# A fused attention and expert kernel: one stored k, split per item by GpSimd, with smaller transposes and a new item order

## The chip, the cores and the metric

The kernel runs on one core of a Trainium2 chip. The metric is the device time of one execution in microseconds (us); lower is better. The engines are TensorE (PE; its weight loads are listed as PEld), VectorE (DVE), ScalarE (ACT), GpSimd (POOL) and SyncE (SP), which here only issues DMAs.

## The reference, cut to what matters

```python
x = x + tanh(g_xattn) * attention(layernorm(x), ctx)   # x: 8 x 512 x 256, ctx: 8 x 1601 x 128
x = x + tanh(g_ffn)   * experts(layernorm(x))          # 2 layers, top 2 of 6 experts + 2 shared

# attention: 16 heads of depth 16
q, k, v    = heads(x @ Wq + bq), heads(x @ Wk + bk), heads(x @ Wv + bv)
y          = softmax(causal(q k^T / 4)) v
qc, kc, vc = heads(x @ Wcq + bcq), heads(ctx @ Wck + bck), heads(ctx @ Wcv + bcv)
y         += softmax(qc kc^T / 4) vc
out        = y @ Wp + bp
```

## The kernel before, in words

The kernel is a row of stages. `stage_project` goes over the 8 batches: PE computes q, k and v in 23 outputs per batch (six PSUM banks in turn), DVE and ACT drain them, SP writes them to DRAM. A number is held as a high part that fp32r represents and a low remainder; products are made of such parts. ACT drains the high part of each k output, DVE its low part (line 393), and `write` stores both to `k_parts`, two arrays of 2113 columns per row. Near its end the stage already fetches the first item's k and q on ACT's queue (`First.load_rows`), and GpSimd makes the first item's query parts.

`stage_attend` goes over 32 items (a batch and four heads). The two halves of the partitions hold two heads each. In each half K has rows 0-15, 16-31 and 32-47 (`KPART`: high, low, high) and ones below; Q has its own parts beside them, so that one fp32r matmul over 64 rows sums the products. K and Q have three buffers each. Per item there are:

- 40 MAX events ("M"): two matmuls (32 times line 880 for the context, 8 times line 868 for self) and a DVE maximum (lines 800, 797), through two PSUM buffers `R`. An item's MAX events run one item ahead.
- 2 SHIFT events ("H"): a transpose of the maxima (line 938), DVE lines 814 and 816, and four small DMAs on SP (`shift_rows`, line 684) into Q. `scores` (line 892, "S") of the item's first context tile waits for the context shift's DMAs; the 13th tile and later use the self shift's.
- 34 pairs of score matmuls, four ACT exponentials per key tile (line 849), 32 AV events ("A", line 907). The four last key tiles are masked on GpSimd (line 783).
- 2 OUT events ("O"): ACT copies the sums to `O`, PE transposes (line 942), DVE divides (lines 821, 826), GpSimd adds self and context (line 788), SP stores.

The order of PE's, DVE's and ACT's work is the string `ORDER`, one letter per event, read once per item. SP and GpSimd have orders of their own, which bear on this change. SP, per item n: `load(n + 2)` (18 DMAs of 88 KB, straight into K, line 661; it waits until all scores of item n-1 are issued), `load_values(n + 2)`, `clear(n)`, the load of x for a later stage in every fourth item, `shift_rows(n, SELF)`, `load_queries(n + 3)` (12 DMAs into the single buffer `qraw`, line 672; it waits until GpSimd has split the queries of item n+2), `store(n - 1)`, `shift_rows(n + 1, CROSS)`. GpSimd, per item n: `values(n + 1)`, `queries(n + 2)` (one cast of 128 x 2048, line 114, and two subtractions of 16 x 2048, line 118), four masks, the sum of the two outputs.

`stage_mix` (projection, norm, router) and `stage_experts` follow. Stages are blocks; every engine finishes one before any begins the next.

Of the kernel before, what the change touches and what calls it, by code (L numbers as in the profile page):

```python
# [40 lines left out]
KPART = [0, 1, 0]  # L41
# [65 lines left out]
def written(tag, batches):  # L107

    return (32 if tag[0] in "kc" else 16) * batches + 1
# [55 lines left out]
class First:  # L165


    def __init__(self, r_):
        self.K, self.Q = r_.sb("K0", [P, 2, NKE], F32R), r_.sb("Q0", [P, 2, 2, T], F32R)
        self.qraw = r_.sb("qraw", [P, 2, 2, T])  # L170
        self.vraw = r_.sb("vraw0", [P, NKT, GC])
        self.zero = r_.sb("zero", [64 - KROWS, 2, 2, T])
        self.part, self.mx = r_.sb("part", [P, 2, 2, QT, 4]), r_.sb("mx", [P, 2, 2, 2, QT])
        self.s_ld, self.s_vld, self.s_fill = r_.sem("ld0"), r_.sem("vld0"), r_.sem("fill0")
        self.s_qld, self.s_hi, self.s_lo = r_.sem("qld"), r_.sem("qhi"), r_.sem("qlo")
        self.s_wr = {n: r_.sem("wr_" + n) for n in WRITES}

    def clear(self, pool):

        pool.memset(self.zero[:, :, :, :], 0.0).then_inc(self.s_fill, 1)  # L180
        for h in range(2):
            pool.wait_ge(self.s_fill, h + 1)
            pool.memset(self.K[64 * h + 32:64 * h + 64, :, :].bitcast(F32), 1.0).then_inc(self.s_fill, 1)
        pool.wait_ge(self.s_fill, 3)

    def load_zeros(self, eng):

        eng.wait_ge(self.s_fill, 3)
# [5 lines left out]
    def load_rows(self, eng, h, r, QS, KS):  # L194

        rows = slice(64 * h + r * D, 64 * h + (r + 1) * D)
        eng.dma_start(self.K[rows, :, 0:NK].bitcast(F32),
                      KS[KPART[r]].rearrange("(i p h d) c -> i h d p c", i=NI, p=2, h=2)[0, h]).then_inc(self.s_ld, 16)
# [8 lines left out]
def stage_project(nc, a, QS, KS, VS, const, first):  # L207
    with ExitStack() as ctx:
# [14 lines left out]
        kpart = r_.sb("kpart", [P, 2, KC, NK], F32R)  # L223
# [30 lines left out]
        NSP = len(split)  # L254

# [12 lines left out]
        r_.prime({s_fin.name: NO})  # L268
        with nc.Block() as block:

            @block.sync
            def _(sp):
# [11 lines left out]
                def write(b, tag):  # L284
# [4 lines left out]
                    sp.wait_ge(s_fin, NO * (b + 1) + ks[-1] + 2)  # L289
# [12 lines left out]
                def body(b, more, more2):  # L302
# [8 lines left out]
                    sp.wait_ge(s_fin, NO * (b + 2) + 1)  # L311
# [11 lines left out]
            def _(pool):  # L323
# [14 lines left out]
                for n in range(4, B):  # L338
                    power(n)
                pool.wait_ge(first.s_qld, 16 * 14)  # L340
                split_queries(pool, first.Q, first.qraw, first.s_hi, first.s_lo, 0)

            @block.vector
            def _(dve):
# [36 lines left out]
                def body(b, more):  # L381
                    for k, o in enumerate(outs):
# [7 lines left out]
                        if k in rank:  # L390
                            tile, cg, c0, n, bias = parts(o)
# [46 lines left out]
            def _(act):  # L438
# [22 lines left out]
                def body(b, more, early=None):  # L461
                    seen = set()
                    for k, o in enumerate(outs):
# [9 lines left out]
                        if o[3] not in seen:  # L473
                            act.wait_ge(s_wr[o[3]], 32 * b + 1)
                            seen.add(o[3])
                        act.wait_ge(s_out, b * NO + k + 2)
                        act.activation(tile[:, 0, cg, c0:c0 + n], acc[k % NBANK][:, 0:n], ACT.Identity,
# [18 lines left out]
            def _(pe):  # L496
# [10 lines left out]
                def body(b, more):  # L507
                    for k, o in enumerate(outs):
# [10 lines left out]
                        prev = k - NBANK if k >= NBANK else max(i for i in range(NO) if i % NBANK == k) - NO  # L519
                        pe.wait_ge(s_fin, NO * (b + 1) + prev + 2)  # L520
# [34 lines left out]

def stage_attend(nc, a, QS, KS, VS, YS, XS, XR, idf, idm, mqm, first, early):

# [5 lines left out]
    with ExitStack() as ctx:  # L563
# [7 lines left out]
        zero, part, mx = first.zero, first.part, first.mx  # L571
        sh = [r_.sb(f"sh{k}", [G * QT, 2, P], F32R) for k in range(2)]
        O = [r_.sb(f"O{k}", [P, T]) for k in range(2)]
        den = r_.sb("den", [P, 2, QT, G])
        yk = [r_.sb(f"y{k}", [P, QT, G, D]) for k in range(2)]
# [5 lines left out]
        s_ld = [r_.sem(f"ld{u}") for u in range(NU)]  # L581
# [3 lines left out]
        s_xs, s_xr, s_one = r_.sem("xs"), r_.sem("xr"), r_.sem("one")  # L585
# [7 lines left out]
        FIRST, LOADS, QLOADS = 6, 6 * (len(KCUT) - 1), 12  # L593
        XC = 402
# [18 lines left out]
        def halves(s):  # L613

            c0, mid = st_cols(s), T // 2
            if s < CTXT:
# [3 lines left out]
        ORDER = ("AMSMASMAMSAMSMASMAMSAMSMASOMSAMSAMSMASHA"  # L620
                 "MSMASMAMSAMSMASMAMSAMSMASMAMSAMSMASMAMSA"
                 "MSMASMAHSMAMSASMMSAASMMSASMASO")
# [24 lines left out]
        with nc.Block() as block:  # L647

            @block.sync
            def _(sp):  # L650
                def load(n):
                    u = n % NU
                    if n >= NU:
                        sp.wait_ge(s_st, NST * (n - NU + 1))
                    for r in range(3):
                        if r == 2 and n < NU:
                            sp.wait_ge(s_one, 4 * (n - 1) + 2)
# [1501 lines left out]
```

## Time and profile before

| what | us |
|---|---|
| median of 3 runs | 2446.66 (2443.14 to 2447.9) |
| span of the profiled execution, first to last instruction | 2439.5 |
| projections, first instruction to the last v write's issue | 215.5 |
| one item of the attention, steady | 42.0 |
| PE busy | 2341.3 |
| DVE busy | 1907.3 |
| ACT busy | 1562.4 |
| POOL busy | 814.8 |

The times given are for the whole program; the profile lists one execution, of which only the span is known, not a time beside it. A busy engine is one whose instructions cover the time; PE's ends are modelled, so its share is an upper bound.

### The profile page before, as it was taken

How to read it: one execution, taken by the hardware profiler on the slowest of the kernel's cores; microseconds unless marked ns; L12 is line 12 of the kernel's file. 1: busy time of each engine (PE TensorE's matmuls, PEld its weight loads, DVE VectorE, ACT ScalarE, POOL GpSimd, SP SyncE). 2: the span in 40 equal slices, each digit the busy share in tenths (PEclk: the TensorE clock that was granted, in tenths of full speed). 3: DMA queues.
4: the chain of work that ended last, by engine and by line, in shares of the span. 5: the costliest groups of instructions: out<-in, count | busy, mean ns of one | idle time of the engine just before them, and what ended most of it. 6: DMA issues, size and time to landing. Idle time of an engine off the chain costs nothing. (4 is left out here: it accounts for less than half of the span.)

```text
span 2439.5 us, 55485 instructions
## 1 busy us (share of the span) xinstructions
PE 2341.3 (96%) x20198; PEld 1482.4 (61%) x20198; DVE 1907.3 (78%) x3186; ACT 1562.4 (64%) x3328; POOL 814.8 (33%) x630
## 2 busy tenths in 40 slices
PE   7878999999999999999999999998999999999996
PEld 7865444444444444444444444477888888888885
DVE  7969899999999999999999999566543655655747
ACT  3331688888888888888888888864344533543542
POOL 0205342333424242433334242022332523523514
PEclk9997899999999999999999999997999999999998
DMA  7999554645454544546454543162143522522623
GB/s 281 367 343 306 93 101 83 104 73 97 81 86 80 91 81 81 95 76 103 73 94 84 82 82 64 38 205 96 59 126 120 148 68 80 153 68 80 209 84 109
DMA packets 176967, 289.20 MB, mean 119 GB/s; under 512 B 48775, under 2 KB 115470, under 8 KB 175310
## 3 DMA queue, kind: packets, MB, share of 16 engines
q1 hardware_dynamic: 163358, 249.03, 43.0%
q0 software_dynamic: 12288, 33.57, 4.5%
q10 hardware_dynamic: 1072, 3.23, 0.5%
q8 instruction: 163, 2.67, 0.5%
q14 instruction: 86, 0.70, 0.1%
HBM read 165.10 MB, written 119.29 MB: 117 GB/s over the span
## 5 line engine op out<-in xcount | busy, mean ns | idle before, releaser
L849 ACT ACTIVATE at_P<-at_ST 128x512 f32<-128x512 f32 (+4 forms) x2176 | 1097.4, 557 | 256.8 <-PE at_ST L892 204.8
L800 DVE TENSOR_REDUCE f_part<-at_R 128x2 f32<-128x804 f32 x1024 | 954.0, 989 | 30.9 <-PE at_R L880 17.1
L907 PE MATMUL at_OP<-at_P,at_V 128*32 128x256 f32 x8192 | 635.0, 385 | 3.3 <-ACT at_O L857 0.9
L892 PE MATMUL at_ST<-at_Q,at_K 64*128 64x512 f32 (+4 forms) x1428 | 309.7, 422 | 0.6 <-ACT at_P L849 0.6
L907 PEld LDWEIGHTS at_OP<-at_P,at_V 128*32 128x32 f32 x8192 | 165.7, 108 | 233.3 <-ACT at_P L849 156.7
L880 PE MATMUL at_R<-at_K,at_Q 64*128 64x402 f32 x1344 | 281.3, 413 | 0.0
L797 DVE TENSOR_REDUCE f_mx<-at_R 128x2 f32<-128x256 f32 (+3 forms) x256 | 205.1, 822 | 53.8 <-PE at_R L873 48.9
L783 POOL TENSOR_SCALAR_AFFINE_SELECT at_P<-at_P 128x512 f32<-128x512 f32 x128 | 81.2, 635 | 470.5 <-ACT at_P L849 470.5
L892 PEld LDWEIGHTS at_ST<-at_Q,at_K 64*128 64x128 f32 (+1 forms) x1428 | 149.6, 181 | 119.1 <-ACT at_P L849 106.1
L880 PEld LDWEIGHTS at_R<-at_K,at_Q 64*128 64x128 f32 x1344 | 126.1, 184 | 157.5 <-DVE f_part L800 99.7
L1876 DVE TENSOR_TENSOR ex_ab<-ex_bank,ex_sg 128x256 f32<-128x256 f32 x148 | 62.7, 424 | 195.8 <-ACT ex_sg L1959 178.7
L1038 POOL DMA_INDIRECT sorted<-c_XR,c_IDX x128 | 126.9, 991 | 216.7 <-DVE c_bcmp L1114 86.8
L1819 POOL DMA_INDIRECT ex_gb<-expert_rows,c_IDX x128 | 126.1, 986 | 207.4 <-DVE ex_ab L1876 115.8
L118 POOL TENSOR_TENSOR at_Q<-f_qraw,at_Q 16x2048 fp32r<-16x2048 f32 x42 | 192.7, 4588 | 3.3
L1959 ACT ACTIVATE ex_sg<-ex_bank 128x256 f32<-128x256 f32 x148 | 56.7, 383 | 184.4 <-PE ex_bank L100 184.4
L880 PE MATMUL at_R<-f_K,f_Q 64*128 64x402 f32 x704 | 154.9, 437 | 9.7 <-DVE f_part L800 6.7
L892 PE MATMUL at_ST<-f_Q,f_K 64*128 64x512 f32 (+4 forms) x748 | 162.9, 425 | 0.5 <-ACT at_P L849 0.5
L788 POOL TENSOR_TENSOR at_ysum<-at_y 128x256 f32<-128x256 f32 x32 | 23.3, 729 | 400.7 <-DVE at_y L826 400.7
L98 PE MATMUL ex_bank<-c_WH,ex_xbL 128*128 x296 | 143.7, 485 | 0.0
L880 PEld LDWEIGHTS at_R<-f_K,f_Q 64*128 64x128 f32 x704 | 68.6, 192 | 97.5 <-DVE f_part L800 67.5
L100 PE MATMUL ex_bank<-c_WH,ex_xbH 128*128 x296 | 117.0, 395 | 0.0
L99 PE MATMUL ex_bank<-c_WL,ex_xbH 128*128 x296 | 116.7, 394 | 0.0
(249 smaller groups left out, 4417.3 us busy)
## 6 DMA issues: line engine op xcount, KB each, us to landing
k_parts<-pj_kpart SPq DMA_DIRECT2D x32, 800.5 KB, 7.7
f_qraw<-q_rows SPq DMA_DIRECT2D x372, 64.0 KB, 2.8
at_K<-k_parts SPq DMA_DIRECT2D x252, 88.0 KB, 5.2
expert_rows<-ex_rb SPq DMA_DIRECT2D x148, 128.0 KB, 1.8
ex_xb<-sorted SPq DMA_DIRECT2D x72, 256.0 KB, 3.1
v_items<-pj_vbuf SPq DMA_DIRECT2D x8, 2176.0 KB, 11.2
at_K<-k_parts SPq DMA_DIRECT2D x126, 88.1 KB, 5.5
f_K<-k_parts SPq DMA_DIRECT2D x120, 88.0 KB, 5.2
```

The costliest lines, as they stand in the source:

```text
L98: pe.matmul(out, wL, xH, start=start, stop=False)
L99: pe.matmul(out, wH, xL, start=False, stop=False)
L100: return pe.matmul(out, wH, xH, start=False, stop=stop)
L118: pool.tensor_tensor(q[rows, :, :, :], raw[rows, :, :, :], q[rows, :, :, :].bitcast(F32), ALU.subtract).then_inc(s_lo, 1)
L797: dve.tensor_reduce(mx[:, SELF, :, p, q], buf[:, :, 0:(q + 1) * P], AX.X, ALU.max).then_inc(s_drain, 1)
L800: dve.tensor_reduce(part[:, :, p, q, c], buf[:, :, 0:XC], AX.X, ALU.max).then_inc(s_drain, 1)
L849: act.activation(Pt[(NKT * n + s) % NP][0:rows, h, c0:T], ST[(NST * n + s * G + h) % NB][0:rows, c0:T], ACT.Exp, scale=SCALE).then_inc(s_e ...
L880: ins = pe.matmul(buf[:, h, 0:XC], Q[u][r0:r0 + 64, CROSS, p, q * P:(q + 1) * P], K[u][r0:r0 + 64, p, at:at + XC], start=True, stop=True)
L892: pe.matmul(ST[t % NB][0:rows, c0:T], K[n % NU][half, p, keys], Q[n % NU][half, kind, p, c0:T], start=True, stop=True).then_inc(s_st, 1)
L907: ins = pe.matmul(OP[32 * h:32 * h + 2 * D, at], V[n % 2][0:rows, key_tile(s), h, :], Pt[(NKT * n + s) % NP][0:rows, h, at], start=s in (0 ...
L1038: pool.indirect_dma_start(XS[h], bass.IndirectOffsetOnAxis(ap=self.IDX[h][:, j, t:t + 1], axis=0), XR[:, h * self.HT + t, :], None).then_i ...
L1819: pool.indirect_dma_start(gb[n % NGB][j][:, :], None, RS[h], bass.IndirectOffsetOnAxis(ap=R.IDX[h][:, j, t:t + 1], axis=0)).then_inc(s_ga[ ...
```

## The change

- `stage_project` stores k once, unsplit (`k_rows`); DVE's low-part instruction and one of the two writes go. Semaphores are counted anew.
- `First` gets one buffer `kraw` of the size of K. `load(n)` fetches into `kraw` (the same 18 DMAs, from one array), and waits until GpSimd has split the keys of item n-1. GpSimd makes K by `split_rows`: a `tensor_scalar` (times 0 or 1 per partition, times 1) and a `tensor_tensor` subtraction, each over 128 partitions x 4226. `queries` becomes the same pair over 128 x 2048.
- GpSimd's order is now `values(n + 1)`, `keys(n + 2)`, the sum of item n-1, `queries(n + 2)`, masks of n.
- SP's order is `load(n + 2)`, `load_values(n + 2)`, `clear(n)`, `shift_rows(n, SELF)`, `load_queries(n + 3)`, `shift_rows(n + 1, CROSS)`, `store(n - 1)`; x is loaded in `stage_mix` instead.
- OUT transposes are eight of 64 rows instead of four of 128, SHIFT transposes two of 64 rows instead of one of 128. `ORDER` is a new string of the same letters.

```diff
-def split_queries(pool, q, raw, s_hi, s_lo, n):
-    pool.tensor_copy(q[:, :, :, :], raw[:, :, :, :]).then_inc(s_hi, 1)
-    pool.wait_ge(s_hi, n + 1)
-    for h in range(2):
-        rows = slice(64 * h + 2 * D, 64 * h + 3 * D)
-        pool.tensor_tensor(q[rows, :, :, :], raw[rows, :, :, :], q[rows, :, :, :].bitcast(F32), ALU.subtract).then_inc(s_lo, 1)
-    pool.wait_ge(s_lo, 2 * n + 2)
+def split_rows(pool, out, raw, low, s_hi, s_lo, done):
+    pool.tensor_scalar(out, raw, low, 1.0, ALU.mult, ALU.mult).then_inc(s_hi, 1)
+    pool.wait_ge(s_hi, done)
+    pool.tensor_tensor(out, raw, out.bitcast(F32), ALU.subtract).then_inc(s_lo, 1)
+    pool.wait_ge(s_lo, done)
...
+    def split_keys(self, pool, K, n):
+        split_rows(pool, K[:, :, 0:NK], self.kraw[:, :, 0:NK], self.low[:, 0:1], self.s_hi, self.s_lo, 2 * n + 1)
+    def split_queries(self, pool, Q, n):
+        split_rows(pool, Q[:, :, :, :], self.qraw[:, :, :, :], self.low[:, 1:2], self.s_hi, self.s_lo, 2 * n + 2)
...
-                    for part in range(2):
-                        row = KS[part].rearrange("(b r) c -> b r c", b=B)[bass.ds(b, 1), cg * P:(cg + 1) * P, c0:c0 + n]
-                        sp.dma_start(row.rearrange("o r c -> (o r) c"), tile[:, part, cg, c0:c0 + n].bitcast(F32)).then_inc(s_wr[tag], 16)
+                    row = KS.rearrange("(b r) c -> b r c", b=B)[bass.ds(b, 1), cg * P:(cg + 1) * P, c0:c0 + n]
+                    sp.dma_start(row.rearrange("o r c -> (o r) c"), tile[:, cg, c0:c0 + n]).then_inc(s_wr[tag], 16)
...
+                pool.wait_ge(first.s_ld, 16 * 6)
+                first.split_keys(pool, first.K, 0)
                 pool.wait_ge(first.s_qld, 16 * 14)
-                split_queries(pool, first.Q, first.qraw, first.s_hi, first.s_lo, 0)
+                first.split_queries(pool, first.Q, 0)
...
-                            dve.wait_ge(s_h, b * NSP + rank[k] + 2)
-                            dve.scalar_tensor_tensor(tile[:, 1, cg, c0:c0 + n], bank[:, 0:n], bias,
-                                                     tile[:, 0, cg, c0:c0 + n].bitcast(F32), ALU.add, ALU.subtract
-                                                     ).then_inc(s_fin, 1)
...
                 def load(n):
-                    u = n % NU
-                    if n >= NU:
-                        sp.wait_ge(s_st, NST * (n - NU + 1))
+                    sp.wait_ge(first.s_lo, 2 * n - 1)
                     for r in range(3):
...
-                                sp.dma_start(K[u][rows, :, c0:c1].bitcast(F32),
+                                sp.dma_start(first.kraw[rows, :, c0:c1],
...
                     shift_rows(n, SELF)
                     if n + 3 < NI:
                         if (n + 3) % NG == 0:
                             batch_written((n + 3) // NG)
                         load_queries(n + 3)
+                    if n + 1 < NI:
+                        shift_rows(n + 1, CROSS)
                     if n >= 1:
                         store(n - 1)
...
+                def keys(n):
+                    if n >= NU:
+                        pool.wait_ge(s_st, NST * (n - NU + 1))
+                    pool.wait_ge(first.s_ld, keys_in(n))
+                    first.split_keys(pool, K[n % NU], n)
...
                 for n in range(NI):
                     if n + 1 < NI:
                         values(n + 1)
+                    if n + 2 < NI:
+                        keys(n + 2)
+                    if n:
+                        both(n - 1)
                     if n + 2 < NI:
                         queries(n + 2)
...
-                        ins = pe.transpose(buf[0:G * QT, 0, 0:P], mx[:, e[2]].rearrange("p h r q -> p (h r q)"), idf[:, :])
+                        for h in range(2):
+                            r0 = slice(64 * h, 64 * h + 64)
+                            ins = pe.transpose(buf[:, h, 0:64], mx[r0, e[2], :], idf[r0, r0])
...
                         for q in range(QT):
-                            ins = pe.transpose(buf[:, 0, q * P:(q + 1) * P], O[e[2]][:, q * P:(q + 1) * P], idf[:, :])
+                            for h in range(2):
+                                r0 = slice(64 * h, 64 * h + 64)
+                                ins = pe.transpose(buf[:, h, q * 64:(q + 1) * 64], O[e[2]][r0, q * P:(q + 1) * P], idf[r0, r0])
```

## Rows read from the trace of the kernel before

**Rows 1.** Busy time by stretch: projections, one ordinary batch, steady attention.
```profile
core 0: us, PE busy (x) PEld busy (x) DVE busy (x) ACT busy (x) POOL busy (x), PEclk, DMA share, GB/s
0.00:200.00 200.00, 165.97 (x961) 150.79 (x962) 163.18 (x353) 66.69 (x102) 32.62 (x33) 0.95 0.93 335
...
25.00:50.00 25.00, 25.00 (x166) 23.27 (x164) 21.56 (x50) 9.31 (x15) 1.01 (x1) 1.00 0.85 310
...
500.00:1000.00 500.00, 497.76 (x5309) 232.77 (x5306) 459.81 (x585) 420.68 (x834) 183.68 (x108) 1.00 0.50 85
```

**Rows 2.** Timeline of POOL in the steady attention: start, length, instruction, idle before.
```profile
922.03 0.63 POOL L783 TENSOR_SCALAR_AFFINE_SELECT at_P<-at_P 128x512 f32<-128x512 f32 x1 [9.35 <-ACT at_P L849]
...
945.45 9.21 POOL L118 TENSOR_TENSOR f_Q<-f_qraw,f_Q 16x2048 fp32r<-16x2048 f32 x2
964.04 0.64 POOL L783 TENSOR_SCALAR_AFFINE_SELECT at_P<-at_P 128x512 f32<-128x512 f32 x1 [9.39 <-ACT at_P L849]
```

**Rows 3.** Timeline of SP's DMA issues in the same two items.
```profile
912.70 5.47 SPq L672 DMA_DIRECT2D f_qraw<-q_rows  x12
...
927.80 9.65 SPq L661 DMA_DIRECT2D f_K<-k_parts  x18
...
954.68 6.24 SPq L672 DMA_DIRECT2D f_qraw<-q_rows  x12
960.96 0.58 SPq L689 DMA_DIRECT2D y_rows<-at_ysum  x1
964.59 2.65 SPq L684 DMA_DIRECT2D at_Q<-at_sh  x4
```

**Rows 4.** Timeline, PE: the first scores of the next item.
```profile
928.02 0.57 PE L892 MATMUL at_ST<-at_Q,at_K 64*128 64x512 f32 x2
```

**Rows 5.** Busy time by 2 us stretches during one key fetch.
```profile
941.00:943.00 2.00, 2.00 (x24) 0.89 (x24) 1.97 (x4) 1.80 (x4) 1.24 (x2) 1.00 1.07 122
943.00:945.00 2.00, 2.00 (x24) 0.89 (x16) 1.81 (x3) 1.89 (x4) 2.00 (x2) 1.00 0.90 316
```

**Rows 6.** Line 661 in that fetch: issues (first and last start), time to landing.
```profile
L661 SPq DMA_DIRECT2D f_K<-k_parts x18: 318/423/1817, 927.8 to 937.0; - x18
...
DMA to landing us min/median/max: 2.8/5.8/7.9
```

**Rows 7.** Groups of POOL's instructions over the whole span.
```profile
L118 POOL TENSOR_TENSOR at_Q<-f_qraw,at_Q 16x2048 fp32r<-16x2048 f32 x42 | 192.7, 4588 | 3.3
...
L114 POOL CAST at_Q<-f_qraw 128x2048 fp32r<-128x2048 f32 x21 | 39.8, 1894 | 9.5 <-DMA f_qraw<-q_rows 9.5
L788 POOL TENSOR_TENSOR at_ysum<-at_y 128x256 f32<-128x256 f32 x32 | 23.3, 729 | 400.7 <-DVE at_y L826 400.7
...
L1268 POOL TENSOR_SCALAR c_SEL<-c_SEL 96x128 bf16<-96x128 bf16 x1 | 0.6, 554 | 0.1
```

**Rows 8.** Timeline of SP: v writes at batch ends, first fetch of the attention.
```profile
40.41 0.39 SPq L313 DMA_DIRECT2D v_items<-pj_vbuf  x1
...
61.55 0.39 SPq L313 DMA_DIRECT2D v_items<-pj_vbuf  x1
...
134.23 0.38 SPq L313 DMA_DIRECT2D v_items<-pj_vbuf  x1
...
215.48 0.38 SPq L313 DMA_DIRECT2D v_items<-pj_vbuf  x1
216.51 10.14 SPq L672 DMA_DIRECT2D f_qraw<-q_rows  x12
```

**Rows 9.** Waits between 140 and 200 us.
```profile
DVE pj_vbuf L418 <- issue: 14.2, 1, 14.2
```

**Rows 10.** Timeline of POOL: the first item's queries and its first mask.
```profile
185.96 1.89 POOL L114 CAST f_Q<-f_qraw 128x2048 fp32r<-128x2048 f32 x1 [20.89 <-DMA f_qraw<-q_rows]
...
291.59 0.64 POOL L783 TENSOR_SCALAR_AFFINE_SELECT at_P<-at_P 128x512 f32<-128x512 f32 x1 [21.33 <-ACT at_P L849]
```

**Rows 11.** The page's DMA issues: the load of x that moves.
```profile
c_XR<-in_x SPq DMA_DIRECT2D x8, 512.0 KB, 8.9
```

More of the change, by code:

```diff
@@ L107, in written @@
 def written(tag, batches):
[L109 to L119 removed]
+    return 16 * batches + 1
+def split_rows(pool, out, raw, low, s_hi, s_lo, done):
[3 more added lines that the diff above has]
+    pool.wait_ge(s_lo, done)
 class Constants:
@@ L169, in __init__ @@
         self.K, self.Q = r_.sb("K0", [P, 2, NKE], F32R), r_.sb("Q0", [P, 2, 2, T], F32R)
-        self.qraw = r_.sb("qraw", [P, 2, 2, T])
+        self.qraw, self.kraw = r_.sb("qraw", [P, 2, 2, T]), r_.sb("kraw", [P, 2, NKE])
+        self.low = r_.sb("low", [P, 2])
         self.vraw = r_.sb("vraw0", [P, NKT, GC])
         self.zero = r_.sb("zero", [64 - KROWS, 2, 2, T])
-        self.part, self.mx = r_.sb("part", [P, 2, 2, QT, 4]), r_.sb("mx", [P, 2, 2, 2, QT])
+        self.part, self.mx = r_.sb("part", [P, 2, 2, QT, 4]), r_.sb("mx", [P, 2, P])
         self.s_ld, self.s_vld, self.s_fill = r_.sem("ld0"), r_.sem("vld0"), r_.sem("fill0")
-        self.s_qld, self.s_hi, self.s_lo = r_.sem("qld"), r_.sem("qhi"), r_.sem("qlo")
+        self.s_qld, self.s_hi, self.s_lo = r_.sem("qld"), r_.sem("hi"), r_.sem("lo")
         self.s_wr = {n: r_.sem("wr_" + n) for n in WRITES}
@@ L196, in load_rows @@
         rows = slice(64 * h + r * D, 64 * h + (r + 1) * D)
-        eng.dma_start(self.K[rows, :, 0:NK].bitcast(F32),
-                      KS[KPART[r]].rearrange("(i p h d) c -> i h d p c", i=NI, p=2, h=2)[0, h]).then_inc(self.s_ld, 16)
+        eng.dma_start(self.kraw[rows, :, 0:NK], KS.rearrange("(i p h d) c -> i h d p c", i=NI, p=2, h=2)[0, h]
+                      ).then_inc(self.s_ld, 16)
         q = QS.rearrange("(i p h d) (k c) -> i h k d p c", i=NI, p=2, h=2, k=2)
@@ L254, in stage_project, with finished @@
         NSP = len(split)
+        plain = [k for k, o in enumerate(outs) if o[0] not in "kc"]
+        place = {k: j for j, k in enumerate(plain)}
+        NPL = len(plain)
+        def finished(k, b):
+            return (s_h, NSP * (b + 1) + rank[k] + 2) if k in rank else (s_fin, NPL * (b + 1) + place[k] + 2)
         def parts(o):
@@ L517, in body @@
                             pe.wait_ge(s_wL, weight[k] + 2)
-                        prev = k - NBANK if k >= NBANK else max(i for i in range(NO) if i % NBANK == k) - NO
-                        pe.wait_ge(s_fin, NO * (b + 1) + prev + 2)
+                        if k >= NBANK:
+                            pe.wait_ge(*finished(k - NBANK, b))
+                        else:
+                            pe.wait_ge(*finished(max(i for i in range(NO) if i % NBANK == k), b - 1))
                         if o[0] in "qk":
@@ L552, in _, with stage_attend @@
                 body(B - 1, False)
-def stage_attend(nc, a, QS, KS, VS, YS, XS, XR, idf, idm, mqm, first, early):
+def stage_attend(nc, a, QS, KS, VS, YS, XS, idf, idm, mqm, first, early):
     with ExitStack() as ctx:
@@ L725, in _ @@
                         load_queries(n + 3)
+                    if n + 1 < NI:
+                        shift_rows(n + 1, CROSS)
                     if n >= 1:
                         store(n - 1)
-                    if n + 1 < NI:
-                        shift_rows(n + 1, CROSS)
-                    else:
+                    if n + 1 == NI:
                         for u in range(2):
@@ L1157, in stage_mix @@
         s_w, s_b, s_r, s_f, s_y = early.s_w, early.s_b, early.s_r, early.s_f, [early.s_y, r_.sem("y1")]
-        s_so = [r_.sem(f"so{u}") for u in range(2)]
+        s_so, s_xr = ([r_.sem(f"{n}{u}") for u in range(2)] for n in ("so", "xr"))
         s_T, s_yH, s_yL, s_op, s_x1, s_st, s_ag, s_var, s_rs, s_nm, s_xf = (
@@ L2116, in build @@
             early = Early(Res(nc, tail, "ea_"))
-            stage_attend(nc, a, QS, KS, VS, YS, XS, XR, idf, idm, mqm, first, early)
+            stage_attend(nc, a, QS, KS, VS, YS, XS, idf, idm, mqm, first, early)
+        XR = r_.sb("XR", [P, B * QT, C])
         w = {n: r_.sb(n, [P, NX, KC, 2, IW], F32R) for n in ("WH", "WL")}
```

116 lines of the change are left out of this document (58 added, 58 removed).

## Prediction

> **What bounds the kernel now.** I read first the busy time by stretch [rows 1]. In the steady attention PE is busy 99.6% and DVE 92% of the time at the full clock; POOL works 37% and the DMA engines half of it. So the item time, 42.01 us from one item's first mask to the next's [rows 2], is set by the order in which PE and DVE hand buffers to each other, and GpSimd and the DMAs look free. Shares don't tell whether they are free at the moment that counts, so I read next the timelines of POOL and SP through one item [rows 2, 3], then the DMA engines during one key fetch [rows 5, 6], then what GpSimd's instructions cost [rows 7]. For the projections I read when each batch's v write is issued [rows 8] and which waits lie between [rows 9].
>
> What is to be seen: SP issues the context shift's four DMAs at 964.59, 0.55 us after the first mask of its item; in the item before, the next item's first scores come 6.0 us after the first mask (922.03 to 928.02) [rows 2, 4]. SP's work ahead of it ends with the store at 961.54, 3.05 us before [rows 3]: SP waits for the shift, not the shift for SP. That is the slack on which the change leans.
>
> **Projections.** Removed: DVE's low part of k (10 instructions per batch) and half of the k writes. Ordinary batches are 21.1 us apart (40.41 to 61.55), the last three intervals take 81.25 us (134.23 to 215.48) [rows 8], 17.8 more than three of 21.1. With the DMA engines 93% busy over the stage at 335 GB/s [rows 1], a wait of 14.2 us in which DVE's drain of v sees no instruction ready lies there [rows 9]. In an ordinary batch PE already has no gap (25.00 of 25.00 us [rows 1]), so DVE's saving gives nothing; what can return is the DMA part. Bounds: nothing, and 17.8. But the first item's split now holds the stage's end: GpSimd got its last early rows at 185.96, 29.5 us ahead of the last v write [rows 8, 10]. Then 11.3 us of splitting ended in time; now it is 19.9 (worked out below). If PE's end came forward by the whole 17.8, GpSimd, whose last rows I let come forward by 5 us (an estimate: a good third of the excess lies ahead of them), would end at about 201. I take the attention's first SP issue at 202 instead of 216.51: 14 us gained, bounds 5 and 18.
>
> **The price of a split.** A subtraction costs 4588 ns for 2048 columns and 729 for 256 [rows 7]; the number of partitions differs, but the line through both, 178 ns + 2.153 ns per column, gives 9.28 us for 4226 columns. The `tensor_scalar` is not there in this form. From below: a cast at 1894 ns for 2048 columns, 0.925 per column, so 3.7 to 3.9 us for the keys and 1.9 for the queries. From above: the subtraction's own 9.3 and 4.6; and one tiny `tensor_scalar` took 554 ns for 128 columns [rows 7], which per column would be 27 us for both together. It has one tensor input like the cast, and a fixed part must weigh much in 128 columns, so I take the cast's price: 3.7 and 1.9. Keys: 3.7 + 9.3 = 13.0; queries: 1.9 + 4.6 = 6.5; with 0.2 us between halves, 19.9 together. The Trainium skill (GPSIMD Engine Reference, performance versus the Vector engine) puts a body of up to two operations at 1.03 cycles per element at 1.2 GHz; by it, an estimate, the two would take 5.4 us instead of my 5.6. No run here shows it yet.
>
> GpSimd's work per item rises by 19.9 - 11.1 (the cast and 9.21 [rows 2, 7]) = 8.8 us on top of 183.68 in 500 us, about 15.4 in 42 [rows 1]: 24 of 42. By share it fits. It is the place that costs.
>
> **The new ring.** `kraw` and `qraw` are single buffers, and both SP and GpSimd take work strictly in order. Follow one item: SP issues `load(n + 2)`; GpSimd's `keys(n + 2)` waits until all of it has landed; `queries(n + 2)` is behind it on GpSimd; SP's `load_queries(n + 3)` waits for `queries(n + 2)`; `shift_rows(n + 1, CROSS)` and the store are behind that on SP; and `load(n + 3)` is behind those. That closes, once per item, without PE or DVE in it. Before, the fetch went straight into K beside it all. The ring's length:
>
> - key fetch, first issue to last landing: 927.8 to 937.0 for issues, the last landing 5.8 to 7.9 us later; the DMA engines are full (1.07) at 122 GB/s until 943, and the rate leaps to 316 once the keys give way to the wide v fetch [rows 5, 6]. I take 16.4 (bounds 15.0 and 17.1);
> - keys 13.0, sum of the two outputs 0.73 [rows 7], queries 6.5, gaps 0.3;
> - issue of 12 query DMAs, 5.47 and 6.24 in turn [rows 3]: 5.9;
> - four shift DMAs 2.65, store 0.58 [rows 3], gaps 0.2.
>
> Sum: 16.4 + 13.0 + 0.7 + 6.5 + 0.3 + 5.9 + 2.7 + 0.6 + 0.2 = 46.3 us. That is 4.3 more than the 42.0 that PE and DVE need. PE meets it in the first context scores of the next item, which wait for the shift; MAX and AV events stand behind these in PE's order, so DVE and ACT stop too. Masks are late by nothing: queries end 37.3 us after the key fetch's first issue (16.4 + 13.0 + 0.7 + 6.5 + gaps), and an item's first mask is wanted at about 36.9 (0.9 for the shift to land after the fetch's first issue, then 36.0 from first scores to first mask, 928.02 to 964.04 [rows 2, 4]); the ring's own shift comes later and decides.
>
> **Start and end.** From SP's first issue at 202: first query fetch 8 (10.14 before [rows 8]; less is queued ahead), key fetch 17, splits 20: keys and queries of item 1 are there at 247. Then `load_queries(2)` 6, `load(2)` 16.4, splits 20: 289. The first mask, naturally at 202 + 75 (291.59 less 216.51 [rows 8, 10]) = 277, waits for that. Six for `load_queries(3)` and three for the shift: `load(3)` starts at 298, item 1 runs right behind. 28 turns of 46.3 bring `load(31)` to 1594.4; item 29's first mask follows 36.9 later at 1631.3, and items 30 and 31, with no fetch ahead, at 42.0 each: 1715.3. Before, item 31's first mask was at 291.59 + 31 x 42.01 = 1593.9. So the attention ends 121 us later, the 14 of the projections already taken in.
>
> **Edits at nothing.** The 64-row transposes and the new `ORDER` move PE and DVE inside an item. DVE is idle 40.2 of 500 us, 3.4 per item [rows 1]; that bounds the gain, 105 us over the items. It stays hidden while PE waits 4.3 us per item for the ring; without the ring I would take 0.3 per item, 10 in all, for nothing in the rows says that more of the idle time goes. A loss is hidden up to 4.3. A half-clock spell behind a stall is hidden by the same. The load of x (8.9 us to landing [rows 11]) leaves SP's queue, where it stood ahead of the self shift, and enters the next stage ahead of its first y; bounds there 0 to 3 us, hidden by the other early loads.
>
> **The sum.** 2439.5 + 121 = 2561; the median is 7.2 above the profiled span and I keep that: 2568. One us in the ring is 28 us in the time.
>
> **Rivals.**
> *Ring hidden (the other side).* If the key fetch ran at the wide v fetch's 316 GB/s, its 1.58 MB (18 x 88 KB) would take 5 us and the ring 35. The ring decides from 42.0, that is from a fetch of 12.1 us. Then only the 14 us and some 10 of the order stay: 2423. Against it: the rows show full DMA engines at 122 GB/s with nothing else under way. The Trainium skill (SBUF, the DMA setup-cost knee) gives 2 us plus bytes / 436 GB/s for one transfer, some 6 us for these bytes, which is this rival; the same page (Door 1: the DMA port swizzle) gives 16 partitions only four ports, about 109 GB/s, and this trace's 122 agrees with the latter.
> *Slow `tensor_scalar`.* At the subtraction's price the ring is 8.3 longer: 54.6, and the time 2568 + 30 x 8.3 = 2817. At the tiny instruction's per-column price, 21 longer: some 3200.
> *Cancelled.* A ring of 43 (fetch 15, query issues 5.5, gaps gone, a faster `tensor_scalar`) costs little more than the projections give: 2470 to 2520, and at 42.3 no change at all.
>
> **Chances and range.** Ring as summed, within 45 to 49: 0.71, own range 2530 to 2645. Slower GpSimd beyond that: 0.11. Shorter ring: 0.06 slower, 0.02 no change. Hidden ring: 0.10. The range 2490 to 2700 holds the first, most of the short ring and the mildest of the slow cases, some 0.8. Faster by over 0.2% (which a measurement of this kernel can tell from no change): 0.10; within: 0.02; slower: 0.88.
>
> **What would show it.** Right: SP's key fetches 46 us apart; a wait of PE at the first scores, 3 to 5 us in each item; DVE's share in the attention down to 84%; POOL's `tensor_scalar` near 3.7 us; in the projections the last batches near 21 us apart. Wrong: key fetches 42 us apart with a landing under 12 us, or `keys` over 15 us.

## The result, and the profile after

The changed kernel takes 2586.91 us (median of 4 runs, 2583.59 to 2590.29), the kernel before in the same job 2447.28 (4 runs): a ratio of 1.0581, 95% interval 1.0567 to 1.0595. It is slower by 140 us, where 121 was forecast. The profiled execution spans 2588.6 us, against 2439.5.

The two spans by stage, from the first DMA issue that SP makes in each:

| stage | before | after | difference |
|---|---|---|---|
| projections, to the attention's first SP issue | 216.5 | 201.1 | -15.4 |
| attention, to the mixing stage's first SP issue | 1385.4 | 1541.8 | +156.4 |
| mixing stage | 100.1 | 106.2 | +6.1 |
| experts | 737.5 | 739.6 | +2.1 |

**The attention.** First the busy time by stretch, the same three as in [rows 1].

```profile
core 0: us, PE busy (x) PEld busy (x) DVE busy (x) ACT busy (x) POOL busy (x), PEclk, DMA share, GB/s
0.00:200.00 200.00, 176.08 (x1048) 161.84 (x1048) 132.30 (x302) 71.80 (x112) 43.45 (x40) 0.97 0.83 284
25.00:50.00 25.00, 25.00 (x166) 23.57 (x165) 16.62 (x41) 9.59 (x16) 1.01 (x1) 1.00 0.76 263
500.00:1000.00 500.00, 458.13 (x4906) 218.86 (x4903) 413.83 (x529) 380.07 (x754) 261.84 (x108) 0.94 0.43 73
```

In the steady attention nothing is full any more. PE fell from 99.6% to 91.6%, DVE from 92% to 83%, and POOL, which got the new work, is at 52% (37% before). No share names the cause; it takes the timelines, to be read beside [rows 2, 3]. First SP:

```profile
956.17 0.58 SPq L706 DMA_DIRECT2D y_rows<-at_ysum  x1
956.80 8.56 SPq L678 DMA_DIRECT2D f_kraw<-k_rows  x18
965.40 0.42 SPq L694 DMA_DIRECT2D at_vraw<-v_items  x1
965.87 0.89 SPq L724 DMA_DIRECT2D sorted<-f_zero  x2
977.33 2.67 SPq L701 DMA_DIRECT2D f_Q<-at_sh  x4
994.06 5.58 SPq L689 DMA_DIRECT2D f_qraw<-q_rows  x12
999.68 3.00 SPq L701 DMA_DIRECT2D at_Q<-at_sh  x4
1002.72 0.58 SPq L706 DMA_DIRECT2D y_rows<-at_ysum  x1
1003.35 9.31 SPq L678 DMA_DIRECT2D f_kraw<-k_rows  x18
```

Then POOL, same item:

```profile
961.33 1.09 POOL L761 COPY at_V<-f_vraw 128x1088 f32<-128x1088 f32 x1 [8.43 <-PE at_OP L923]
973.45 3.80 POOL L114 TENSOR_SCALAR at_K<-f_kraw,f_low 128x4226 fp32r<-128x4226 f32 x1 [11.03 <-DMA f_kraw<-k_rows]
977.34 9.26 POOL L116 TENSOR_TENSOR at_K<-f_kraw,at_K 128x4226 fp32r<-128x4226 f32 x1
986.67 0.73 POOL L786 TENSOR_TENSOR at_ysum<-at_y 128x256 f32<-128x256 f32 x1
987.38 1.98 POOL L114 TENSOR_SCALAR at_Q<-f_qraw,f_low 128x2048 fp32r<-128x2048 f32 x1
989.45 4.58 POOL L116 TENSOR_TENSOR at_Q<-f_qraw,at_Q 128x2048 fp32r<-128x2048 f32 x1
```

Read them as one chain. SP issues the key fetch from 956.80; POOL waits 11.03 us for its landing and starts on the keys at 973.45; it ends the queries at 994.03; SP issues the next query fetch at 994.06, then the shift at 999.68, the store, and the next key fetch at 1003.35. No gap in this turn, from 956.80 to 1003.35, is longer than 0.1 us. PE pays at the first scores of the next item:

```profile
999.79 0.29 PE L923 MATMUL at_OP<-at_P,at_V 128*32 128x128 f32 x4
1003.85 0.80 PE L908 MATMUL at_ST<-at_Q,at_K 64*128 64x512 f32 x2 [3.77 <-DMA at_Q<-at_sh]
```

Over the whole span, PE's list of waits is headed by the shift rows' transfers:

```profile
PE at_ST L908 <- DMA at_Q<-at_sh: 78.8, 20, 5.2
PE at_ST L908 <- DMA f_Q<-at_sh: 34.9, 9, 5.1
```

That is 29 waits of 2.7 to 5.2 us, 113.7 us in all, where the kernel before had none. The turn, part by part, as the mean over items 3 to 30 of the starts and ends in these timelines:

| part | forecast us | measured us |
|---|---|---|
| key fetch, first issue to start of the split | 16.4 | 16.69 |
| keys, sum, queries on GpSimd, with gaps | 20.5 | 20.56 |
| query issues | 5.9 | 6.22 |
| shift | 2.65 | 2.71 |
| store, gaps | 0.8 | 0.83 |
| turn | 46.3 | 47.01 |

**The projections.** The last v write and the attention's first fetch, beside [rows 8]; the last three intervals before it are 22.9, 25.2 and 20.7 us (131.21, 154.09, 179.26, 200.00):

```profile
200.00 0.39 SPq L334 DMA_DIRECT2D v_items<-pj_vbuf  x1
201.06 8.15 SPq L689 DMA_DIRECT2D f_qraw<-q_rows  x12
```

The last rows of GpSimd's early split and of DVE's drain of v in the same stretch, from two timelines:

```profile
194.53 4.61 POOL L116 TENSOR_TENSOR f_Q<-f_qraw,f_Q 128x2048 fp32r<-128x2048 f32 x1
195.34 4.64 DVE L436 TENSOR_TENSOR pj_vbuf<-pj_acc,pj_bvrow 128x256 f32<-128x256 f32 x13 [2.73 <-PE pj_acc L100]
```

GpSimd is done at 199.14, DVE at 199.98, and the v write goes out at 200.00: DVE's drain released it.

**The mixing stage.** PE waited 2.77 us there for the load of `bu`, which it did not before, and DVE's step on the second tile of the attention's output y waited 5.99 us, against 1.32 before:

```profile
1749.87 1.87 PE L1495 MATMUL mx_tp<-c_bu,ea_wg 128*128 128x1 f32 x8 [2.77 <-DMA c_bu<-in_bup]
1755.00 1.29 DVE L1329 TENSOR_TENSOR mx_yL<-mx_tp,mx_yH 128x512 fp32r<-128x512 f32 x2 [5.99 <-ACT mx_yH L1418]
```

On SP the load of y (1743.26) now stands behind one load of x (1742.83), and that of `bu` (1744.28) behind two (the second at 1743.80). `bu` lands at 1749.83, later than y (1748.13), and PE transposes y only after the instructions on `bu`, at 1752.39. ScalarE waits for that transpose, and DVE for ScalarE.

### The profile page after: what moved, and what is told of

Read it like the earlier page. It is cut to its first block and busy times, and to the rows that moved or that the text cites. A ratio compares the mean times of both kernels' runs of the same rounds, so it can differ in the third digit from the quotient of the medians.

```text
span 2588.6 us, 55974 instructions
## 1 busy us (share of the span) xinstructions
PE 2372.1 (92%) x20518; PEld 1512.7 (58%) x20518; DVE 1858.3 (72%) x3106; ACT 1562.3 (60%) x3328; POOL 1080.5 (42%) x664
## 5 line engine op out<-in xcount | busy, mean ns | idle before, releaser
L923 PE MATMUL at_OP<-at_P,at_V 128*32 128x256 f32 x8192 | 643.9, 396 | 8.2 <-issue 4.8
L908 PE MATMUL at_ST<-at_Q,at_K 64*128 64x512 f32 (+4 forms) x1428 | 332.7, 447 | 79.7 <-DMA at_Q<-at_sh 78.8
L923 PEld LDWEIGHTS at_OP<-at_P,at_V 128*32 128x32 f32 x8192 | 177.9, 111 | 272.7 <-ACT at_P L865 185.0
L908 PEld LDWEIGHTS at_ST<-at_Q,at_K 64*128 64x128 f32 (+1 forms) x1428 | 158.3, 191 | 206.6 <-ACT at_P L865 116.0
L1845 POOL DMA_INDIRECT ex_gb<-expert_rows,c_IDX x128 | 127.0, 993 | 206.5 <-DVE ex_ab L1902 115.2
L908 PE MATMUL at_ST<-f_Q,f_K 64*128 64x512 f32 (+4 forms) x748 | 173.6, 447 | 35.3 <-DMA f_Q<-at_sh 34.9
L116 POOL TENSOR_TENSOR at_K<-f_kraw,at_K 128x4226 fp32r<-128x4226 f32 x21 | 194.2, 9247 | 1.8
L114 POOL TENSOR_SCALAR at_K<-f_kraw,f_low 128x4226 fp32r<-128x4226 f32 x21 | 79.8, 3800 | 252.3 <-DMA f_kraw<-k_rows 196.6
L908 PEld LDWEIGHTS at_ST<-f_Q,f_K 64*128 64x128 f32 (+1 forms) x748 | 82.5, 193 | 100.3 <-ACT at_P L865 61.5
```

What stands on the lines that cost most here:

```text
L116: pool.tensor_tensor(out, raw, out.bitcast(F32), ALU.subtract).then_inc(s_lo, 1)
L908: pe.matmul(ST[t % NB][0:rows, c0:T], K[n % NU][half, p, keys], Q[n % NU][half, kind, p, c0:T], start=True, stop=True).then_inc(s_st, 1)
L923: ins = pe.matmul(OP[32 * h:32 * h + 2 * D, at], V[n % 2][0:rows, key_tile(s), h, :], Pt[(NKT * n + s) % NP][0:rows, h, at], start=s in (0 ...
L1845: pool.indirect_dma_start(gb[n % NGB][j][:, :], None, RS[h], bass.IndirectOffsetOnAxis(ap=R.IDX[h][:, j, t:t + 1], axis=0)).then_inc(s_ga[ ...
```

## The experiments

The question is whether the ring sets the time, or something else that arrived with it: GpSimd's doubled work, the traffic, the clock. Theory: the single buffer `kraw` closes a ring through SP, the DMA engines and GpSimd, and each us in it is 28 us in the time. Rivals: GpSimd's long instructions slow the rest; or another wait would hold the turn near 47 us without the ring.

**1. The context shift ahead of the query fetch.** One issue changes its place in SP's order; the shift needs no GpSimd result, so it leaves the ring.

```diff
                     shift_rows(n, SELF)
+                    if n + 1 < NI:
+                        shift_rows(n + 1, CROSS)
                     if n + 3 < NI:
...
                         load_queries(n + 3)
-                    if n + 1 < NI:
-                        shift_rows(n + 1, CROSS)
```

> The changed kernel with the context shift's four DMAs issued ahead of the next query fetch in SP's order. Ring theory (fetch, keys, sum, queries, query issues, shift, store follow one another once per item, 47.0 us in the changed kernel's trace, without PE in the sum): the shift is no longer late, but the same instructions stand in the ring, and the masks behind the queries on GpSimd hold PE instead; key fetches stay 46 to 48 us apart, the time 2570 to 2600 us. Rival, only the late shift costs: PE's wait at the first scores goes and the item falls to 42 us, the time to about 2435.

Measured: 2524.03 us, ratio 1.0332 (1.0311 to 1.0354). Both expectations missed. The key fetches are 44.9 us apart in the mean: the turn lost 2.1 us, most of the shift's 2.71, and 28 x 2.1 = 60 us is nearly the whole gain of 63. What is missing of the 2.71 is mostly a new wait: in 13 of the 28 turns SP, now holding the shift ahead of the query fetch, waits for it and issues the queries 0.3 to 3.3 us after their split has ended. SP and POOL of this kernel:

```profile
964.57 2.64 SPq L701 DMA_DIRECT2D at_Q<-at_sh  x4
968.12 6.06 SPq L689 DMA_DIRECT2D f_qraw<-q_rows  x12
974.23 0.58 SPq L706 DMA_DIRECT2D y_rows<-at_ysum  x1
974.86 9.37 SPq L678 DMA_DIRECT2D f_kraw<-k_rows  x18
```

```profile
963.56 4.53 POOL L116 TENSOR_TENSOR at_Q<-f_qraw,at_Q 128x2048 fp32r<-128x2048 f32 x1
968.17 1.22 POOL L806 TENSOR_SCALAR_AFFINE_SELECT at_P<-at_P 128x512 f32<-128x512 f32 x2
```

The shift goes out 3.5 us before the queries are split. Now the masks are late: two of them run back to back the moment the queries end (968.17). PE's wait moved from the scores to the values (L923), which stand behind the masks. The list of waits between 300 and 1500 us shows it; the row names only "issue", since a value instruction waits for several masks at once:

```profile
PE at_OP L923 <- issue: 60.0, 17, 6.0
```

I had expected that wait to hold the turn where it was; it only passes the ring's length on to PE.

**2. The key fetch right behind the key split.** The fetch no longer waits for the queries' split, the shift and the store.

```diff
+                    if n == 0:
+                        load(n + 2)
                     if n + 2 < NI:
-                        load(n + 2)
                         load_values(n + 2)
...
                     shift_rows(n, SELF)
                     if n + 3 < NI:
+                        load(n + 3)
                         load_queries(n + 3)
                     if n + 1 < NI:
                         shift_rows(n + 1, CROSS)
```

> The changed kernel with load(n + 3) issued as soon as GpSimd has split the keys of item n + 2, ahead of the query fetch, instead of one item later behind the store. No buffer and no GpSimd work changes. Ring theory: the 16.7 us of the key fetch leave the ring, which falls to about 30 us and is hidden; the item takes 42 to 44 us (the shift's DMAs may land behind the fetches), the time 2435 to 2500 us. Rival, GpSimd's 24 us of work per item or its port shared with VectorE is what costs: nothing changes, 2587.

Measured: 2574.97 us, ratio 1.0535 (1.0506 to 1.0564): missed again, the items are still 46.1 us. But the ring is open now: the keys fetched from 984.94 have landed after 16.4 us, and GpSimd starts on them only at 1012.99. The rows show another wait in its place. SP, then the busy time by stretch, then PE:

```profile
984.94 8.36 SPq L678 DMA_DIRECT2D f_kraw<-k_rows  x18
993.35 5.77 SPq L689 DMA_DIRECT2D f_qraw<-q_rows  x12
1000.15 2.66 SPq L701 DMA_DIRECT2D at_Q<-at_sh  x4
```

```profile
992.00:1000.00 8.00, 7.92 (x96) 3.83 (x94) 7.48 (x11) 6.90 (x15) 0.64 (x1) 1.00 1.07 113
1000.00:1004.00 4.00, 3.98 (x58) 2.31 (x52) 3.33 (x6) 2.66 (x8) 0.73 (x2) 1.00 1.08 127
1004.00:1010.00 6.00, 3.01 (x34) 1.99 (x34) 1.95 (x3) 1.98 (x6) 1.17 (x2) 0.84 0.86 198
```

```profile
1008.02 0.80 PE L908 MATMUL at_ST<-at_Q,at_K 64*128 64x512 f32 x2 [2.99 <-DMA at_Q<-at_sh]
```

SP stood free from 999.12 to 1000.15 and issued the shift as soon as DVE had its rows. The four transfers of 4 KB then took until 1008, 7.9 us from the first issue. My reading is that they stood behind the 2.35 MB of keys and queries issued just before, with the DMA engines full (1.07, 1.08). In the changed kernel the same four were issued at 999.68 and used at 1003.85, 4.2 us. Over the items between 350 and 1510 us it is 7.7 us in the mean (6.4 to 9.1) against 3.9 (3.8 to 4.9), and SP issued the shift at most 1.0 us after DVE had its rows.

**3. Keys, shift, queries.** That reading is tested by one more exchange: the kernel of experiment 2 with the shift ahead of the query fetch, so that only the keys stand before it.

```diff
                         load(n + 3)
+                    if n + 1 < NI:
+                        shift_rows(n + 1, CROSS)
+                    if n + 3 < NI:
                         load_queries(n + 3)
-                    if n + 1 < NI:
-                        shift_rows(n + 1, CROSS)
```

> As the kernel that fetches the keys right behind their split (2575 us), with the cross shift issued ahead of the query fetch instead of behind it. In that kernel the turn stayed at 46 us, and TensorE waited up to 4 us for the shift's small transfers, which lay in the DMA engines behind some 2.3 MB of keys and queries. If that queue is the cause, the shift now stands behind the keys alone, lands sooner, and the items fall to 41.3 to 43.5 us: 2420 to 2490. Rival (the ring of fetch and split still sets the turn, by another route): items stay at 46 us and the time at 2565 to 2585.

Measured: 2429.36 us, ratio 0.9942 (0.9926 to 0.9959). The items fall to 41.3 us, and 146 us go by moving four small DMAs past twelve larger ones. What is left of PE's waits for the shift:

```profile
PE at_ST L909 <- DMA at_Q<-at_sh: 6.3, 3, 5.6
```

So the wait in experiment 2 was for the bytes issued ahead of the shift; SP's own delay, up to 1.0 us, went with it and is too short for the 4.8 us an item that came back. And neither GpSimd's work nor the traffic as such costs PE anything that shows: the kernel before with the new order and transposes, which has neither the ring nor the key split, has items of 41.3 us too (experiment 8).

**4. Two thirds of each key fetch.** The third row group of every key fetch is left out, so the keys' scores are not those of the reference; GpSimd's instructions keep their sizes.

```diff
-                    for r in range(3):
+                    for r in range(2):
```

> The changed kernel with the third of the three row groups of k left out of each fetch in the attention (12 DMAs for 18; the third group keeps the first item's rows, so the scores are not the reference's). GpSimd's work stays. Ring theory: the fetch falls from 16.7 to about 11.3 us, the ring to 41.6, just below PE's and VectorE's own 42: 2435 to 2460 us, and no half-clock spells in the attention. Rival, GpSimd's work is what costs: 2587.

Measured: 2445.33 us (10 runs), ratio 1.0009 (0.9991 to 1.0026). The key fetch takes 12.0 us instead of 16.7 and the ring 42.2, 4.8 shorter; the items lie between 41.3 and 45.4. With GpSimd's work unchanged, 142 us are gone, 28 x 4.8 = 134 of them in the turns: what costs is the fetch in the ring, and GpSimd's work costs nothing beside it. The time fell in the range expected; half-clock spells did not go altogether, six are left between 300 and 1560 us.

**5. Two landing buffers.** A second buffer `kraw1` (paid for with a narrower `mx`), and the key fetch of item n+3 at the head of item n's turn.

```diff
+        kraw, s_kld = [first.kraw, r_.sb("kraw1", [P, 2, NKE])], [first.s_ld, r_.sem("ld1")]
...
-                    sp.wait_ge(first.s_lo, 2 * n - 1)
+                    if n == 2:
+                        sp.wait_ge(s_one, 2)
+                    else:
+                        sp.wait_ge(first.s_lo, max(2 * n - 3, 1))
...
                 for n in range(NI):
+                    if n + 3 < NI:
+                        load(n + 3)
                     if n + 2 < NI:
-                        load(n + 2)
                         load_values(n + 2)
```

> The changed kernel with a second landing buffer for the raw keys, so that the key fetch of item n+3 can go out at the head of item n's turn, when the keys of item n+1 (the last user of that buffer) have long been split. The ring of fetch, split and issue is then cut: what is left on GpSimd is about 24 us an item, on SP the issues, on DVE 38 us. Ring theory (the turn of 47 us is the sum round one buffer): items fall to the 41.3 us that the new order and transposes gave in the kernel before, the half-clock spells go, and the time is about 2405 us (2395 to 2420), under both kernels. Rival (GpSimd's two-pass split over 4226 columns, or the traffic of the fetches, is what slows the items, whatever the buffer): items stay over 45 us and the time over 2530. In between (2440 to 2530) the shift rows' transfers still wait behind the key fetches in the DMA engines.

Measured: 2416.83 us, ratio 0.989 (0.9865 to 0.9914). All items are 41.3 us. POOL and the steady stretch:

```profile
951.23 1.09 POOL L765 COPY at_V<-f_vraw 128x1088 f32<-128x1088 f32 x1 [1.93 <-PE at_OP L930]
952.30 3.80 POOL L114 TENSOR_SCALAR at_K<-f_kraw,f_low 128x4226 fp32r<-128x4226 f32 x1
...
983.99 0.64 POOL L813 TENSOR_SCALAR_AFFINE_SELECT at_P<-at_P 128x512 f32<-128x512 f32 x1 [11.15 <-ACT at_P L872]
```

```profile
500.00:1000.00 500.00, 498.09 (x5522) 237.29 (x5521) 465.78 (x594) 425.52 (x848) 291.49 (x122) 1.00 0.51 84
```

The keys' split starts at once behind the copy of v, since the fetch has long landed, and the masks find POOL idle for 11 us. PE is at 99.6% and the clock at 1.00. GpSimd does more per us than in the changed kernel (291 of 500 us against 262), and nobody waits for it.

**6. And y and `bu` ahead of x.** In the mixing stage `load_y(1)` and the load of `bu` go ahead of the two `load_x`.

```diff
-                load_x(0)
                 load_y(1)
+                sp.dma_start(w["bu"][:, :, :], a["bup"]).then_inc(s_b, 16)
+                load_x(0)
                 load_x(1)
-                sp.dma_start(w["bu"][:, :, :], a["bup"]).then_inc(s_b, 16)
```

> As the kernel with two key buffers, and in the mixing stage the attention output of the second group is loaded before the two x tiles, not between them. In the changed kernel DVE waited 5.99 us there for ScalarE, which waited for that load, and the stage was 5.8 us longer than in the kernel before. If the load of y behind the x load is the cause, this kernel is 4 to 6 us faster than the one with two buffers alone; if the x load itself is (DVE needs x first), it is the same or slower.

Measured: 2413.31 us, ratio 0.9888 (0.9865 to 0.9912), 3.5 us under experiment 5 by the medians, about as much as runs of one kernel differ. The stage itself is clearer: 104.8 us instead of 108.8, and DVE's step on the second y tile waits 1.16 us instead of 6.64 in experiment 5 and 5.99 in the changed kernel:

```profile
1577.24 1.29 DVE L1336 TENSOR_TENSOR mx_yL<-mx_tp,mx_yH 128x512 fp32r<-128x512 f32 x2 [1.16 <-ACT mx_yH L1425]
```

PE's wait for `bu`, 3.72 us in experiment 5, is gone too. The run moves both loads, so it does not tell y from `bu`; the rows of the changed kernel speak for `bu`. This is the fastest version found, 1.1% under the kernel before.

**7. k written twice.** The changed kernel, with every k block written to a second, unused array too: the bytes and issues of before, without DVE's pass.

```diff
                     sp.dma_start(row.rearrange("o r c -> (o r) c"), tile[:, cg, c0:c0 + n]).then_inc(s_wr[tag], 16)
+                    row = KS2.rearrange("(b r) c -> b r c", b=B)[bass.ds(b, 1), cg * P:(cg + 1) * P, c0:c0 + n]
+                    sp.dma_start(row.rearrange("o r c -> (o r) c"), tile[:, cg, c0:c0 + n]).then_inc(s_wr[tag], 16)
```

> The changed kernel, with every k row block written to a second, unused DRAM array as well, as many bytes as the kernel before wrote of k, with none of its DVE work. If the projections got their 15.4 us from the bytes and issues of the second write, most of it comes back: first SP issue of the attention at 213 to 217 us instead of 201.06, and the time near 2600 us. If they got it from DVE, which has one pass less per tile, the stage stays at 201 to 204 us and the time at 2587.

Measured: 2604.64 us, ratio 1.0669 (1.0647 to 1.0691). The attention's first fetch is back at 215.8, and the DMA engines at 94% and 338 GB/s, as in [rows 1]:

```profile
0.00:200.00 200.00, 165.38 (x953) 152.40 (x954) 124.84 (x282) 65.84 (x101) 37.00 (x39) 0.93 0.94 338
214.78 0.38 SPq L336 DMA_DIRECT2D v_items<-pj_vbuf  x1
```

DVE has its lighter load here and the 15 us are gone: they came from the second write alone.

**8. The order and the transposes, apart.** Five kernels exchange only the `ORDER` string, only the transposes, or both; these are the two edits of the change itself:

```diff
-        ORDER = ("AMSMASMAMSAMSMASMAMSAMSMASOMSAMSAMSMASHA"
+        ORDER = ("AMSMASMAMSAMSMASMAMSAMSMASMASMOSAMSMASMA"
...
-                            ins = pe.transpose(buf[:, 0, q * P:(q + 1) * P], O[e[2]][:, q * P:(q + 1) * P], idf[:, :])
+                                ins = pe.transpose(buf[:, h, q * 64:(q + 1) * 64], O[e[2]][r0, q * P:(q + 1) * P], idf[r0, r0])
```

> The kernel before with only the new item order string and the 64-row output and shift transposes. Ring theory: this part is worth little, 0 to -15 us, 2432 to 2447. Rival, the new order or the transposes cost the time: more than 20 us slower than 2447.

> The changed kernel with the item order of the kernel before; the 64-row transposes stay. Added to the kernel before, the new order and the new transposes together were worth 23 us. By the ring theory they are worth nothing here: the turn is set by the ring, and the time stays at 2587 us (2577 to 2595). Rival: TensorE's instruction stream sets the items with the ring in parallel, so that a worse order adds up: 2597 to 2610. The position of the shift's transposes in the order could move the shift's part of the ring by up to 2 us a turn either way, which would show as 2530 to 2645 and in the gap between the shift issue and the key fetch.

> The kernel before with the new item order alone, its transposes left as they were. New order and new transposes together took 23 us off it (0.7 us an item, where the prediction had estimated 0.3). If the transposes carry the gain (TensorE streams fewer columns for them), this kernel stays near 2440 us; if the order does, it comes near 2419. I expect most of it from the order, since the items fell by 0.7 us and the transposes' own time can't give more than a few tenths: 2422 to 2435.

> The kernel with two key buffers and the early load of y, and the item order of the kernel before. In the changed kernel the old order cost nothing (2589 us beside 2587). By the ring theory that was because the ring of 47 us set the turn; with the ring cut TensorE's own stream sets it, and the same edit must cost what it is worth in the kernel before: items of 41.6 to 42.0 us in place of 41.3, and 2423 to 2436 us in place of 2413. Rival (the edit is worth nothing next to a GpSimd split, whatever bounds the turn): 2413.

> The kernel before with the 64-row transposes alone, in its own item order. The new order alone moved nothing (2445 us), and both together took 23 us off; with the transposes in place, the order was worth 10 us in the kernel with two key buffers (items of 41.7 us in place of 41.3). If that holds here too, this kernel's items are 41.7 us and its time 2430 us (2425 to 2435). If the transposes alone carry all of it, it is 2419; if both edits are needed for any gain, it stays at 2443.

| kernel | us | ratio | item us |
|---|---|---|---|
| before, with new order | 2444.95 | 1.0006 (0.9996 to 1.0015) | 42.0 |
| before, with new transposes | 2434.61 | 0.9969 (0.9956 to 0.9981) | 41.7 |
| before, with both | 2419.02 | 0.9902 (0.9881 to 0.9923) | 41.3 |
| changed, with the old order | 2589.13 | 1.0603 (1.0568 to 1.0637) | 47.0 |
| experiment 6, with the old order | 2423.55 | 0.9916 (0.9899 to 0.9932) | 41.7 |

In the changed kernel the old order costs nothing (2589 against 2587), in the kernel of experiment 6 the same edit costs 10 us: what isn't on the chain that sets the turn is worth nothing until the chain is cut. For both edits together I had expected at most 15 us and got 23, and then most of the 23 from the order. By itself it gives nothing; the transposes give 8, and only behind them is the order worth the rest. The transposes' groups, before and with the new ones:

```profile
L942 PE MATMUL at_R<-c_idf,at_O 128*128 128x128 f32 x256 | 42.0, 286 | 0.8 <-ACT at_O L857 0.8
```

```profile
L946 PE MATMUL at_R<-c_idf,at_O 64*128 64x64 f32 x512 | 26.6, 224 | 0.8 <-ACT at_O L857 0.8
```

Over 32 items 15.4 us of PE's busy time go, 0.48 per item, of which the item keeps 0.3. Why the order pays only then stays open.

## Why the prediction was right, point by point

- **What bounds the attention.** Right, with the signs it named: key fetches 47 us apart, DVE at 83% (forecast 84), PE waiting 2.7 to 5.2 us at the first scores. The rivals of a hidden, a cancelled and a much slower ring fell with that. The ring of fetch, split, queries, issues and shift set each turn, and PE and DVE lost their bound. This is shown by experiments 1, 4 and 5, which shorten or cut it with GpSimd's work unchanged.
- **The sum of the ring.** Right in its parts, 0.7 us short in all: the fetch by 0.3, the query issues by 0.3. That is 28 x 0.7 = 20 us; `load(3)` started at 299.02 instead of 298. Item 29's first mask came at 1652.8 instead of 1631.3.
- **The `tensor_scalar`.** 3.80 and 1.98 us measured, 3.7 and 1.9 taken: the cast's price was the right neighbour, the tiny instruction's per-column price was not. The subtraction over 4226 columns took 9.25, forecast 9.28. The Trainium skill (GPSIMD Engine Reference, performance versus the Vector engine) gives by its 1.03 cycles per element an estimate of 5.4 us for the two; the trace has 5.8.
- **The fetch.** The rival with a hidden ring needed 12.1 us; it took 16.7. In the next fetch the DMA engines were full (share 1.10) at 122 GB/s (1009.20 to 1018.00, the last row of the last fence below). The Trainium skill (SBUF, Door 1: the DMA port swizzle) gives 16 partitions four ports, about 109 GB/s; the trace lies 12% above that, and far below the 316 GB/s of the wide v fetch [rows 5].
- **Masks.** In the changed kernel they start 0.1 to 1.4 us behind the queries' end (994.03, 994.13 on POOL), and PE's values waited for nothing worth a row: just in time, as forecast. (The four terms that the prediction names for the queries' end add up to 36.9 us with its gaps, not to 37.3; 37.25 was measured.) Experiment 1 showed how thin that was.
- **Projections.** 15.4 us gained, 14 forecast, and from the DMA traffic (experiment 7). That the numbers agree is luck in part. The prediction let PE's end come forward by the whole 17.8 us and GpSimd's early split hold the stage at 201. The split ended at 199.14, 0.8 us before DVE's last drain of v: it held nothing, and would have only if the rest of the 17.8 had come back. What held the end is that the last three intervals still took 68.8 us, 5.5 more than three of 21.1; one of them was 25.2, where near 21 was named as a sign. In experiment 7 the split ended at 206.5, 8 us ahead of the v write.
- **The new order and transposes.** 0.7 us an item instead of my 0.3, because nothing in the rows priced them; hidden in the changed kernel, as said.
- **The load of x.** Mis-sized: taken as hidden, bounds 0 to 3, where the mixing stage took 6 us more. The stage's other loads lie behind it in the same queue, among them y and `bu`, on which PE waits. With these two ahead of x the stage takes 104.8 us, 4.0 less than in experiment 5 but 1.4 less than in the changed kernel and still 4.7 more than before; the rest stays open.
- **The end.** Items 30 and 31 ran 41.2 and 37.6 us apart, not 42.0 each: 5 us less. From the last first mask to the end it took 857.0 us, where the prediction counted 845.6: 6 more in the mixing stage, 2 in the experts, and 3 by an error of the prediction. It put the last first mask of the kernel before at 1593.9, with 42.01 us for every item. In the trace item 31 came 38.3 us behind item 30, at 1590.69:

```profile
1590.69 0.64 POOL L783 TENSOR_SCALAR_AFFINE_SELECT at_P<-at_P 128x512 f32<-128x512 f32 x1 [18.59 <-ACT at_P L849]
```

  From there to the next stage's first issue it is 11.2 us in both kernels.

Added up: 1 us at the start, 20 in the ring, 5 less in the last two items and 11 at the end are 27 us of span over the forecast 2561. The median lay 1.7 below the profiled span this time, not 7.2 above it; so the forecast of 2568 was 19 short. That difference of 9 us in the forecast's favour is luck: nothing in the prediction bears on it.

## What to carry to other kernels

A resource that is busy half the time can still set the period, when a single buffer ties it into a ring with in-order queues: add up one turn of the ring, from a fetch's issue to the next issue into the same buffer, and compare it with the period of the busiest engine. What stands in such a ring counts in every turn: 4.7 us less of fetch took 4.8 us off the turn, and taking out four DMA issues of 2.7 us took off 2.1. What stood outside it, here the item order, counted nothing. A second landing buffer, or a better place in the issue order, cuts it. Here a few bytes that TensorE waited for also waited for the many issued ahead of them (7.7 us behind 2.35 MB, 3.9 behind 0.77 MB), even with the issuing engine idle.

## What the hardware showed that I had not expected

- Four transfers of 4 KB took 7.7 us in the mean from first issue to use behind 2.35 MB (experiment 2), 3.9 us behind 0.77 MB of queries (the changed kernel).
- In each turn of the changed kernel the granted clock fell to 0.50 for 3.4 to 6.8 us. PE's stalls there last 2.7 to 5.2 us, and the fall stands between 3.4 us before the stall's end and 0.5 us after it. In experiment 2 a stall of 2.06 us, up to 1191.62, was followed by such a spell from 1192.38. Busy time by stretch round one stall of the changed kernel:

```profile
999.00:1002.40 3.40, 1.08 (x18) 0.64 (x16) 1.52 (x2) 0.89 (x4) 1.24 (x2) 0.99 0.30 77
1002.40:1009.20 6.80, 5.35 (x44) 2.98 (x48) 2.63 (x4) 3.17 (x6) 1.09 (x1) 0.50 0.71 115
1009.20:1018.00 8.80, 8.80 (x92) 3.79 (x92) 8.50 (x10) 7.46 (x15) 0.00 (x0) 1.00 1.10 122
```

  PE was busy 1.08 of 3.40 us; the clock then stood at 0.50, the lower level of 1.2 GHz, for 6.8 us, of which the first 1.5 belong to the stall (it ends at 1003.85), and was back at 1.00 (2.4 GHz) from 1009.2. With the stalls gone (experiment 5) the stretch from 500 to 1000 us shows 1.00. The turn's length is accounted for by the ring's own parts, so these spells cost the changed kernel nothing that I can find.
